# Splitting the loads of the first attention stage over more semaphores and reordering its first operations

## What was changed

The first two groups of loads become four: X alone ("start"), the constants ("consts"), the context with the key weights ("x0"), and the query weights with the recurrence's vectors ("x0q"). The vectors move from third place to sixth in the queue. TensorE waits for X and the constants, turns the tokens and spreads the scale, then multiplies the keys, and then waits for the query weights. VectorE begins the layer norm when X is there, spreads the keys right behind it, and starts the softplus after that. ScalarE scales the queries before its part of the softplus. GpSimd begins with the constants.

```diff
@@ Attention.tensor
-        g.feed.wait(pe, self.group)
+        if self.r:
+            g.feed.wait(pe, self.group)
         if self.ln:
             g.fill_tensor(pe, self.group + ".start")
             self.ln.tensor(pe)
+        if self.r == 0:
+            self.keys_tensor(pe)
+            g.feed.wait(pe, "x0q")
         pe.wait_ge(g.ln["ready"], self.turns)
@@ Attention.scalar
-        if self.r == 0:
-            g.a0.softplus_scalar(a)
         a.wait_ge(s["queries"], r + 1)
         a.activation(self.qT.rearrange("p f n -> p (f n)"), g.PS[0:R, 0, 0:FC * P], ACT.Copy,
                      scale=self.scale).then_inc(s["q_kept"], 1)
+        if self.r == 0:
+            g.a0.softplus_scalar(a)
@@ Attention.vector
         if self.r == 0:
-            g.a0.softplus_start(v)
+            g.feed.wait(v, "consts")
         if self.r in (0, 3):
             self.spread_keys(v, range(BT))
+        if self.r == 0:
+            g.feed.wait(v, "x0q")
+            g.a0.softplus_start(v)
@@ setup
-    feed.group("start", [(g.X[:, :], ins["x"]), (g.consts[:, :], ins["consts"]), load("a0vec")])
-    feed.group("x0", [(g.ctx32[:, :], ins["ctx32"]), load("x0k"), load("x0q")])
+    feed.group("start", [(g.X[:, :], ins["x"])])
+    feed.group("consts", [(g.consts[:, :], ins["consts"])])
+    feed.group("x0", [(g.ctx32[:, :], ins["ctx32"]), load("x0k")])
+    feed.group("x0q", [load("x0q"), load("a0vec")])
@@ program, tensor
-                for group in ("start", "x0", "x0vo", "f0", "a0"):
+                for group in ("start", "consts", "x0", "x0q", "x0vo", "f0", "a0"):
                     g.feed.place(group)
                 g.feed.wait(pe, "start")
-                st["x0"].keys_tensor(pe)
+                g.feed.wait(pe, "consts")
                 st["x0"].tensor(pe)
@@ program, gpsimd
-                g.feed.wait(p, "start")
+                g.feed.wait(p, "consts")
```

## The computation

```python
x = x + _L0_xattn_ref(_layernorm(x), ctx_512, Wq, Wkv_expand, Wout)   # first stage: 16 heads of 16
x = x + _L0_attn_ref(_layernorm(x), ..., forget_lambda)               # second: gated recurrence

def _L0_xattn_ref(q, latent_kv, Wq, Wkv_expand, Wout):
    qp = q @ Wq.T
    k, v = split(latent_kv @ Wkv_expand.T)
    scores = where(causal, qh @ kh.T / sqrt(16), min)
    return (softmax(scores) @ vh) @ Wout.T
```

## Where the time went without the edit

| what | value |
|---|---|
| median of 3 runs | 353.53 us (352.3 to 355.43) |
| the profiled execution's own time | 350.59 us |
| span of its slowest core, shown in the profile | 348.8 us |
| TensorE matmul busy | 302.3 us, 87% |
| VectorE, ScalarE, GpSimd busy | 160.0, 117.2, 39.4 us |
| chain that ended last, by engine | PE 69%, DVE 15%, ACT 5%, DMA 4% |
| issue of X, consts, a0vec | at 0.74, 1.18, 1.65 us |
| issue of ctx32, x0k, x0q | at 2.12, 2.71, 3.33 us |

### One profiled run, no edit

The page is one execution under the profiler, slowest core; times in us unless marked ns, Lnnn a source line. Parts: engine busy times, 40 slices in busy tenths (PEclk is TensorE's granted clock), DMA queues, the critical chain, the costliest instruction groups (busy, mean ns, idle before and its releaser), DMA issues.

```text
span 348.8 us, 4877 instructions; the slowest of 8 cores (338.3 to 348.8 us)
## 1 busy us (share of the span) xinstructions
PE 302.3 (87%) x1849; PEld 206.1 (59%) x1849; DVE 160.0 (46%) x385; ACT 117.2 (34%) x277; POOL 39.4 (11%) x60
## 2 busy tenths in 40 slices
PE   1897799899997898899999978887999988999973
PEld 1574396795665345545556745574677776666621
DVE  1657623575843854141223013315983123835474
ACT  1126321125862533023442313242222423840321
POOL 2005996000001100000000000020000000001010
PEclk9989998999999698569999989999999978999997
DMA  6996994363003996018977995900899900000000
GB/s 124 297 340 158 272 308 157 104 182 95 0 3 133 288 296 192 2 53 252 245 221 257 274 295 142 318 4 1 193 248 287 277 2 0 2 1 2 1 2 15
DMA packets 20000, 52.68 MB, mean 151 GB/s; under 512 B 3398, under 2 KB 5672, under 8 KB 19368
## 3 DMA queue, kind: packets, MB, share of 16 engines
q1 hardware_dynamic: 19976, 52.36, 52.1%
HBM read 52.22 MB, written 0.13 MB: 150 GB/s over the span
## 4 chain that ended last, share of the span: by engine, by line
PE 69%; DVE 15%; ACT 5%; DMA 4%; issue 3%; SPq 2%; POOL 1%; DVEq 0%; ACTq 0%
PE PS L441 25%; PE PS L1321 5%; PE PS L1783 3%; DMA ring_wide<-in_x3wide 3%; PE PS L835 2%; PE PS L1015 2%; PE PS L923 2%; PE PS L1030 2%; PE PS L1001 2%; PE PS L340 2%; PE PS L958 2%; PE PS L310 2%; PE PS L794 2%; DVE at_Kbd L389 2%; PE PS L1314 2%
## 5 line engine op out<-in xcount | busy, mean ns | idle before, releaser
L441 PE MATMUL PS<-ring_stream,xnT 128*128 128x352 f32 (+1 forms) x136 | 54.3, 543 | 0.0
L441 PEld LDWEIGHTS PS<-ring_stream,xnT 128*128 128x128 f32 x136 | 26.3, 197 | 19.6 <-issue 13.2
L146 POOL TENSOR_TENSOR ln_rstd<-ln_var_eps,consts 128x1 f32<-128x1 f32 x13 | 7.2, 554 | 242.3 <-DVE ln_var_eps L127 211.1
L1321 PE MATMUL PS<-ring_stream,at_PT 128*128 128x256 f32 (+1 forms) x118 | 28.3, 383 | 0.0
L1438 DVE SCALAR_TENSOR_TENSOR f_h<-PS,f_p,f_sg 128x176 f32<-128x176 f32 (+1 forms) x24 | 11.7, 515 | 33.6 <-PE PS L441 33.4
L1783 PE MATMUL PS<-zeros 128*128 128x512 bf16 x90 | 25.4, 401 | 1.6 <-DVE q_am L1731 0.9
L1321 PEld LDWEIGHTS PS<-ring_stream,at_PT 128*128 128x128 f32 (+1 forms) x118 | 21.5, 192 | 2.4
L1357 ACT ACTIVATE f_sg<-PS 128x352 f32<-128x352 f32 (+1 forms) x17 | 9.0, 527 | 32.7 <-PE PS L441 28.2
L122 DVE BATCH_NORM_STATS2 ln_stats<-PS 128x6 f32<-128x256 f32 x9 | 3.9, 432 | 31.1 <-PE PS L1030 13.3
L1125 DVE TENSOR_REDUCE la_nmx<-PS 128x2 f32<-128x514 f32 x16 | 11.1, 691 | 13.9 <-PE PS L958 13.9
L1364 ACT ACTIVATE at_PT<-PS 128x256 f32<-128x256 f32 (+1 forms) x17 | 8.2, 484 | 22.6 <-PE PS L1314 22.6
(11 more groups left out here) (317 smaller groups left out, 573.2 us busy)
## 6 DMA issues: line engine op xcount, KB each, us to landing
ring_stream<-in_f1stream SPq DMA_DIRECT2D x24, 512.0 KB, 5.8
ring_stream<-in_f2stream SPq DMA_DIRECT2D x18, 352.0 KB, 6.2
ring_stream<-in_x1wide SPq DMA_DIRECT2D x8, 448.0 KB, 8.3
ring_stream<-in_f2stream SPq DMA_DIRECT2D x9, 384.0 KB, 6.3
ring_fold<-in_x1down SPq DMA_DIRECT2D x4, 640.0 KB, 14.6
ring_fold<-in_x3down SPq DMA_DIRECT2D x8, 320.0 KB, 7.9
ring_wide<-in_x3wide SPq DMA_DIRECT2D x8, 320.0 KB, 8.1
ring_fold<-in_x3narrow SPq DMA_DIRECT2D x8, 288.0 KB, 8.9
```

The costliest lines, as they stand in the source:

```text
L441: mm = pe.matmul(out, lhsT, rhs, start=(n == 0), stop=(n == len(pairs) - 1))
L1321: mm = pe.matmul(self.total, self.hT[0:cw, n % 2, i, :], w[0:cw, i * D:(i + 1) * D], start=False, stop=(n == self.N - 1 and i == len(self. ...
```

## On the chip

The edit saved 1.1% of the run time.

| | before | after |
|---|---|---|
| median of 20 runs each, taken side by side | 354.03 us (350.5 to 357.11) | 349.66 us (347.12 to 354.29) |
| ratio after to before, 95% interval | | 0.9894 (0.9861 to 0.9928) |
| the profiled execution's own time | 350.59 us | 349.45 us |
| span of its slowest core | 348.8 us (core 1) | 347.6 us (core 0) |

The change made the kernel about 1.1% faster: 0.0106 of 354.03 us is 3.75 us, with an interval of 2.5 to 4.9 us.

What follows compares the result with a forecast made beforehand. The prediction took the kernel's head to be bound by latency: late loads, then one dependent chain through TensorE, ScalarE and VectorE. Scores at 10.1 instead of 12.6 us remove 2.5 us, giving 351.0 us, range 348.8 to 353.4 us.

Steps and rivals of the forecast that it cites:

- X lands near 2.8 us: Head of the kernel: X lands near 2.8 us, where the layer norm had waited until 5.81 us for the small vectors.
- Norm and turning are over by about 5.8 us: First stage: layer norm and turning of the tokens end by about 5.8 us, while the weights are still in flight.
- The keys start near 5.9 us and their spreading ends near 9.5 us: First stage: keys run 1.19 us from about 5.9 us; spreading, 2.35 us, ends near 9.5 in place of 12.5 us.
- The queries wait for the vectors until about 7.4 us: First stage: queries wait until about 7.4 us, then 2.08 us and about 0.6 us of copy put scores near 10.1 us.
- The softplus moves into idle time: First stage: the softplus moves into idle time, and nothing is added to the chain.
- The gain reaches the end nearly whole: After the scores: next loads keep their order and land before use, so the 2.5 us reach the end nearly whole.
- The strongest way to the other side: Later stage: low clock shifted onto some 12 us of dense matmuls costs 6.5 us more, giving about 357.5 us.
- The likeliest case: Whole kernel: time within 1% of before, chance 0.72; faster by over 1% had 0.23, slower by over 1% 0.05.

## Afterwards

### Why the prediction was right

The kernel got faster by 1.06% (interval 0.7 to 1.4%), 349.66 against 354.03 us, and the forecast had been 351.0 us from 353.53 us, a gain of 2.5 us. The main cause is that the scores of the first stage (the products of queries and keys, from which the rest of the stage follows) start 2.56 us earlier (median of the cores 10.16 in place of 12.72 us), because the norm no longer waits for the small vectors, the keys no longer wait for the query weights, and the tokens are turned while the keys' weights are still on their way. With the query multiplication held back until a later load, all else of the change kept, the scores started 3.80 us later than before the change and the mean span of the cores grew by 3.48 us (± 0.37); with them held to 0.72 us earlier than before the span fell by 0.82 us (± 0.28). The time follows that one moment.

Point by point:

- X lands near 2.8 us, so the norm can start then: it started at 2.88 us.
- Norm and turning are over by about 5.8 us, under the weights' flight: the scaled tokens were there at 6.05 us on core 0, which cost nothing, but over the cores at 5.97 to 7.75 us. The forecast gave no wait to the constants, with which the tokens are turned. They landed 2.8 to 4.6 us after their issue, against 2.5 to 2.8 us before, and on three of eight cores turning began only at 4.99 to 5.83 us and held the keys behind it back by 0.3 to 1.0 us. This step was too early there.
- The keys start near 5.9 us and their spreading ends near 9.5 us: 5.74 and 9.42 us on core 0, and at the median of the cores 6.16 and 9.84 us.
- The queries wait for the vectors until about 7.4 us (issue near 3.4 us and up to 4.1 us are 7.5 us) and set the scores near 10.1 us: the scores came at 10.16 us at the median, but mostly for another reason. This step missed. The vectors landed about as late as forecast, 3.3 to 4.3 us after their issue near 3.5 us, yet the queries waited for them on two of eight cores only. On the other six the operand that came last was the spread keys, on three of them behind the landing of the key weights (3.5 to 4.6 us after their issue) and on three behind the constants and turning. The paths ended within some tenths of a microsecond of one another, so it was luck that the size held though the name didn't.
- The softplus moves into idle time: put back ahead of the spreading of the keys, in the otherwise changed kernel, it lengthened the way from keys to scores by about 0.1 us (3.93 in place of 3.83 us). It could nearly as well have stayed.
- The gain reaches the end nearly whole: over six kernels (the whole change, each half of it alone, the softplus put back, and two delays) the mean span moved by 0.94 us for each microsecond at the scores. Split loads with the engines' old order gave 1.29 us at the scores, the engines' new order with the old loads 1.34 us; neither is the cause alone, and they add up.
- The strongest way to the other side, low clock moved onto dense matmuls: the two profiles gave no sign of it; the medians of the granted clock on the two dies were 0.949 and 0.939 before and 0.948 on both after.

The likeliest case had been put within 1%, and the first comparison came out just past it, 3.75 us. The second comparison of the same two kernels came out at 0.9917, about 2.9 us, with a mean span over the cores shorter by 2.09 us (± 0.38). What the first figure has above 2.5 us is within its interval, and no run shows a second cause for it; whether there is a small one stays open.

The Trainium skill's page "DMA: Bandwidth & Descriptors", section "Anatomy of one DMA", has a fixed cost of about 2.0 us in each transfer, most of it completion, fitted there for loads that GpSimd issues. By that fit an estimate for the 128 KB of X is 2.3 us, and this trace's 2.1 us, issued by the sync engine, agrees. The same estimate for the vectors' 3 KB is 2.0 us, and here the traces differ: over the cores 2.5 to 4.1 us in third place of the queue and 3.3 to 4.3 us in sixth, and the measurement decides. A small load is not an early one.

### What to carry to other kernels

A shared semaphore makes every user wait for the group's last load, and a tiny load can be that last one (up to 4.1 us for 3 KB): at the head of a kernel give each consumer a group that holds what it reads and nothing else, and issue in the order of need. Then let the in-order engine do first what is ready first; here either of the two steps alone gave half. In this kernel a gain at the head of the chain of dependent stages came back at the end almost one for one, which a deliberate delay of a known size shows far better than the small gain itself. And look at every core: here the load that set the head was not the same on all, and the slowest core's chain told the story of three of eight.

### What was not expected of the hardware

The constants land later in the new order of loads. Over the executions profiled, they took over 3.5 us from issue to landing on 27 of 48 cores in the six kernels where the context follows them in the queue, 4.9 us at most. In the two kernels where the 3 KB of vectors follow them, they took 2.5 to 2.8 us on all 16 cores. Why is not shown.

The same instructions of the first stage also take very different times from core to core, with or without the change, and the difference, up to 4 us, is larger than the gain. From the start of the scores to the second stage's norm it is 10.7 to 14.6 us before and 10.8 to 14.6 us after. These are the matmuls that compute the values, in the timelines of the kernel after, first on core 0:

```profile
11.44 3.78 PE L448 MATMUL PS<-w_x0v,ctx_kvr 64*128 64x256 f32 x8
```

and on core 1:

```profile
11.86 1.99 PE L448 MATMUL PS<-w_x0v,ctx_kvr 64*128 64x256 f32 x8
```

Eight equal matmuls took 3.78 us on one core and 1.99 us on the other; three of eight cores were that slow there before and four after. The windows of the same stretches, in us, give the length, the busy time of PE, PEld, DVE, ACT and POOL with the number of instructions in brackets, then the granted clock, the DMA share and GB/s. On core 0 of the kernel after:

```profile
11.44:15.22 3.78, 3.77 (x12) 2.50 (x8) 2.08 (x3) 0.63 (x1) 0.00 (x0) 1.00 0.95 288
```

On core 1:

```profile
11.86:13.85 1.99, 1.99 (x12) 1.41 (x8) 1.81 (x3) 0.40 (x1) 0.00 (x0) 1.00 1.02 291
```

Both are recorded with a granted clock of 1.00, the upper level of 2.4 GHz, though one takes 1.9 times as long as the other. The record thus doesn't tell the slow cores here; the durations do. They fit the two levels, 1.2 and 2.4 GHz, but what was granted on the slow cores is not shown. In the Trainium skill's page "TensorE: Matmul & The Clock Gate", section "Part 1: The HAM clock gate", the array starts at half rate, and the number of slow matmuls at the start of one and the same kernel differs from run to run; the trace agrees in so far as 3.78 and 1.99 us stand beside one another in one execution.

This is why the two profile pages mislead when laid side by side: the slowest core of after was slow in these matmuls and that of before was not (1.99 us), so that between these two the second stage's norm starts only 0.93 us earlier (25.07 against 24.14 us), where the mean over the cores is 2.26 us earlier.
